# Adding the old W to each factor step with identity products on TensorE, in a chunked delta-rule attention kernel

## What was changed

For k = 0 to 4, `plus_eye` on VectorE and the tiles AI[0] to AI[4] are gone. TensorE instead puts the old W into psW with four products with the 64x64 identity (512 columns each, `start=True`, two for each parity of heads), issued after the wait for the old W and before the wait for A[k], and then accumulates A[k] times the old W onto it (`start=False`). The sixth step is as before with its AI5. The semaphore s_ai now counts one per chunk in place of six. The words "q by tokens with transposes" in the change's name have no counterpart in the diff: that part is already in the kernel before.

```diff
--- before.py
+++ after.py
@@ -242,7 +242,7 @@
         v_tm = [sb(pa, f"vt{b}", [128, 1024]) for b in range(3)]
         g_sb = sb(pa, "g_sb", [128, 1024])
         A = [sb(pa, f"A{k}", [128, 1024]) for k in range(5)]
-        AI = [sb(pa, f"AI{k}", [128, 1024]) for k in range(6)]
+        AI5 = sb(pa, "AI5", [128, 1024])
         B = [sb(pa, f"B{k}", [128, 1024]) for k in range(5)]
         W = [sb(pa, f"W{k}", [128, 1024]) for k in range(2)]
         Wf = sb(pa, "Wf", [128, 1024])
@@ -633,7 +633,7 @@
             def power_b(u, k):
                 if k == 1:
                     if u > 0:
-                        t.wait_ge(s_ai, 6 * u)
+                        t.wait_ge(s_ai, u)
                 elif k < 4:
                     t.wait_ge(s_a, 4 * u + k)
                 power(u, k - 1, A, B, psX, 64, s_pb)
@@ -644,15 +644,36 @@
                     t.wait_ge(s_w, 6 * u + k)
                 elif u > 0:
                     t.wait_ge(s_m, u)
-                t.wait_ge(s_ai, 6 * u + k + 1)
+
+                def w_old(r, h):
+                    if k == 0:
+                        return k_tm[u % 3][r:r + 64, h * 64:h * 64 + 64]
+                    return W[(k + 1) % 2][r:r + 64, hrow(h) * 64:hrow(h) * 64 + 64]
+
+                if k < 5:
+                    for par in range(2):
+                        for half in range(2):
+                            r, c = half * 64, (half if par == 0 else 1 - half) * 64
+                            if k == 0:
+                                old = k_tm[u % 3][:, :].rearrange("p (a b c) -> p b a c", a=8, b=2)[r:r + 64, par, :, :]
+                            else:
+                                old = W[(k + 1) % 2][r:r + 64, par * 512:par * 512 + 512]
+                            t.matmul(psW[c:c + 64, par * 512:par * 512 + 512], ident_bf[r:r + 64, r:r + 64], old,
+                                     start=True, stop=False, tile_position=(r, c), skip_group_check=True)
+                if k == 0:
+                    t.wait_ge(s_mask, 2 * u + 1)
+                elif k < 5:
+                    t.wait_ge(s_a, 4 * u + k)
+                else:
+                    t.wait_ge(s_ai, u + 1)
+                left = A[k] if k < 5 else AI5
                 for h in range(NH):
                     hr = hrow(h)
                     for s in range(2):
                         r, c = home(h, s, k) * 64, home(h, s, k + 1) * 64
-                        w_old = (k_tm[u % 3][r:r + 64, h * 64:h * 64 + 64] if k == 0
-                                 else W[(k + 1) % 2][r:r + 64, hr * 64:hr * 64 + 64])
-                        ins = t.matmul(psW[c:c + 64, hr * 64:hr * 64 + 64], AI[k][r:r + 64, hr * 64:hr * 64 + 64], w_old,
-                                       start=True, stop=True, tile_position=(r, c))
+                        ins = t.matmul(psW[c:c + 64, hr * 64:hr * 64 + 64], left[r:r + 64, hr * 64:hr * 64 + 64],
+                                       w_old(r, h), start=(k == 5), stop=True, tile_position=(r, c),
+                                       skip_group_check=True)
                 ins.then_inc(s_pw, 1)
 
             def state_m(e):
@@ -849,13 +870,6 @@
                     v.wait_ge(s_tx, t)
                 v.tensor_scalar(xn_tm[:], xbuf(t)[:], mv[:, 0:1], rstd[:, 1:2],
                                 ALU.subtract, ALU.mult).then_inc(s_xn, 1)
-
-            def plus_eye(u, k):
-                if k == 0:
-                    v.wait_ge(s_mask, 2 * u + 1)
-                else:
-                    v.wait_ge(s_a, 4 * u + k)
-                v.tensor_tensor(heads(AI[k][:, :]), heads(A[k][:, :]), by_mask(eye2), ALU.add).then_inc(s_ai, 1)
 
             def factor(u, k):
                 v.wait_ge(s_pw, 6 * u + k + 1)
@@ -890,16 +904,13 @@
                 state = 0 <= e < NT - 1
                 if state:
                     v.wait_ge(s_pa, 5 * e + 5)
-                    v.tensor_tensor(heads(AI[5][:, :])[:, :, 0:32], heads(psX)[:, :, 0:32],
+                    v.tensor_tensor(heads(AI5[:, :])[:, :, 0:32], heads(psX)[:, :, 0:32],
                                     eye2[:, 0:32].unsqueeze(1).broadcast_to([128, 16, 32]), ALU.add).then_inc(s_ai, 1)
                     factor(e, 4)
                 if i + 2 < NT:
                     stats(i + 2)
                 if state:
                     factor(e, 5)
-                if solve:
-                    plus_eye(u, 0)
-                    plus_eye(u, 1)
                 if state:
                     v.wait_ge(s_pm, e + 1)
                     if e > 0:
@@ -926,9 +937,7 @@
                     v.tensor_add(RHS[:, :].rearrange("p (b a c) -> p b a c", b=2, a=8),
                                  v_tm[u % 3][:, :].rearrange("p (a b c) -> p b a c", a=8, b=2),
                                  psY.rearrange("p (b a c) -> p b a c", b=2, a=8)).then_inc(s_rhs, 1)
-                    plus_eye(u, 2)
                     factor(u, 1)
-                    plus_eye(u, 3)
                 if proj:
                     v.wait_ge(s_tk, i + 1)
                     v.tensor_copy(k_fm[i % 3][:], psT).then_inc(s_kfm, 1)
@@ -949,7 +958,6 @@
                     v.tensor_copy(q_fm[i % 3], psT1).then_inc(s_qfm, 1)
                 if solve:
                     factor(u, 3)
-                    plus_eye(u, 4)
                 if ends:
                     x1_half(e, 1)
                 if i + 2 < NT:
@@ -964,7 +972,7 @@
                     prep.on(v.tensor_scalar_mul(nega[:], ab_sb[:, 0:8], -0.5))
                     prep.on(v.tensor_scalar_mul(b01[:], ab_sb[:, 8:16], 0.2))
                     v.wait_ge(s_const, NCONST)
-                    prep.on(v.tensor_copy(heads(AI[5][:, :]), by_mask(eye2)))
+                    prep.on(v.tensor_copy(heads(AI5[:, :]), by_mask(eye2)))
                     assert prep.n == PREP
                 if i == NT + 1:
                     choice_stats(v, env, 1)
```

## What the kernel has to compute

```python
def t_step(M, kv):                       # one token; M is 64x64 per sequence and head
    k_t, v_t = kv
    Mk = jnp.einsum('bhde,bhe->bhd', M, k_t)
    forget = Mk[..., :, None] * k_t[..., None, :]
    write = v_t[..., :, None] * k_t[..., None, :]
    return (M - alpha * forget + beta * write, None)

def chunk_step(M, qkv):                  # one chunk of 64 tokens, 16 heads
    qi, ki, vi = qkv
    ...
    chunk_out = attn_out + 0.1 * mem_out
    M, _ = jax.lax.scan(t_step, M, kv)   # k is normalized before
    return (M, chunk_out)
x = x + attn(layernorm(x))               # q, k, v and output projections of 1024x1024
x = x + ffn(layernorm(x))                # experts, each picks one of 16 tokens
```

## Where the time went without the edit

| | |
|---|---|
| time, median of 3 runs | 1459.55 us (1455.74 to 1460.74) |
| profiled execution: its own time, span of its slowest core | 1467.32 us, 1465.8 us |
| TensorE matmul busy | 1133.4 us, 77% |
| VectorE busy | 1143.0 us, 78% |
| ScalarE busy | 799.5 us, 55% |
| GpSimd busy | 688.3 us, 47% |
| from 400 to 800 us: TensorE / VectorE busy, granted TensorE clock | 317.4 / 346.9 us, 0.95 |

### Its profile

How to read it: one execution, slowest core, us unless ns; L and a number is a source line. 1 busy time by engine, 2 the same in 40 slices (tenths; PEclk the granted TensorE clock), 3 DMA queues, 4 the chain that set the end, 5 groups by cost and what they waited for, 6 DMA issues and landing times. The chain is left out here.

```text
span 1465.8 us, 66323 instructions; the slowest of 8 cores (1441.9 to 1465.8 us)
## 1 busy us (share of the span) xinstructions
PE 1133.4 (77%) x28010; PEld 698.6 (48%) x28256; DVE 1143.0 (78%) x1373; ACT 799.5 (55%) x1178; POOL 688.3 (47%) x564
## 2 busy tenths in 40 slices
PE   1577888778888778877788887775677679987898
PEld 0244444444444444444455444443344466644665
DVE  2279888998888988899898989877568486795766
ACT  0155555555555455555455554544349775488864
POOL 3275666766667756667657676656301000011000
PEclk9799999999999999999999999998659878777777
DMA  9822222222222212222222222113224566652847
GB/s 160 141 40 40 46 49 43 50 45 40 51 45 48 45 43 41 50 45 50 42 44 46 50 48 43 30 25 73 39 90 135 167 210 176 185 182 57 289 122 204
DMA packets 75151, 121.99 MB, mean 83 GB/s; under 512 B 13408, under 2 KB 38000, under 8 KB 74864
## 3 DMA queue, kind: packets, MB, share of 16 engines
q1 hardware_dynamic: 48128, 92.30, 20.9%
q0 software_dynamic: 26736, 25.44, 13.0%
HBM read 117.93 MB, written 41.94 MB: 109 GB/s over the span
## 5 line engine op out<-in xcount | busy, mean ns | idle before, releaser
L858 DVE TENSOR_TENSOR AI<-A,eye 128x1024 bf16<-128x1024 bf16 x155 | 282.7, 1840 | 0.0
L862 DVE CAST W<-psW 128x1024 bf16<-128x1024 f32 x155 | 188.5, 1216 | 29.0 <-PE psW L654 28.0
L410 ACT CAST A<-psXY 128x1024 bf16<-128x1024 f32 x124 | 125.5, 1012 | 140.1 <-PE psXY L609 139.9
L514 PE MATMUL psD<-wk_sb,xnf 128*128 128x512 bf16 x452 | 141.9, 455 | 38.5 <-DMA wv_sb<-wvT 13.0
L654 PE MATMUL psW<-W,AI 64*64 64x64 bf16 x4960 | 75.8, 201 | 105.5 <-DVE AI L858 80.5
L369 POOL TENSOR_TENSOR sq_sb<-kraw 128x1024 f32<-128x1024 f32 x32 | 64.2, 2005 | 196.5 <-ACT kraw L418 196.5
L414 ACT CAST B<-psXY 128x1024 bf16<-128x1024 f32 x124 | 125.9, 1016 | 44.1 <-PE psXY L609 43.9
L1144 POOL TENSOR_TENSOR psel<-permT_sb,gmask_sb 128x256 bf16<-128x256 bf16 x32 | 20.1, 629 | 261.2 <-DVE permT_sb L1376 216.8
L432 ACT CAST o_fm<-psXY 128x1024 bf16<-128x1024 f32 x32 | 32.4, 1012 | 187.0 <-PE psXY L711 187.0
L549 PE MATMUL psD<-wq_sb,xnf 128*128 128x512 bf16 x450 | 114.5, 383 | 21.8 <-issue 11.7
L582 PE MATMUL psD<-wo_sb,o_fm 128*128 128x512 bf16 x480 | 118.3, 390 | 14.4 <-issue 10.8
(11 more groups left out here) (142 smaller groups left out, 2631.9 us busy)
## 6 DMA issues: line engine op xcount, KB each, us to landing
out<-ring SPq DMA_DIRECT2D x64, 256.0 KB, 3.3
ring<-f1d SPq DMA_DIRECT2D x56, 256.0 KB, 4.1
ring<-f2d SPq DMA_DIRECT2D x56, 256.0 KB, 5.1
xy<-x SPq DMA_DIRECT2D x68, 128.0 KB, 2.4
f1d<-f1w POOLq DMA_DIRECT2D x128, 64.0 KB, 2.5
f2d<-f2w POOLq DMA_DIRECT2D x128, 64.0 KB, 2.5
x1d<-x1b SPq DMA_DIRECT2D x64, 128.0 KB, 2.9
xy<-x1d SPq DMA_DIRECT2D x32, 256.0 KB, 3.2
```

The source lines that it names most:

```text
L410: s.copy(A[k][:], src).then_inc(s_a, 1)
L514: ins = t.matmul((psD0, psD1)[hf][:, :], xn_fm[i % 2][:, kc * 128:(kc + 1) * 128], wk_sb[:, kc * 1024 + hf * 512:kc * 1024 + hf * 512 + 51 ...
L858: v.tensor_tensor(heads(AI[k][:, :]), heads(A[k][:, :]), by_mask(eye2), ALU.add).then_inc(s_ai, 1)
L862: v.tensor_copy((Wf if k == 5 else W[k % 2])[:], psW[:, 0:1024]).then_inc(s_w, 1)
```

## Expected

Phase A was taken as bound by TensorE working through its list in order. Gains of 3.8 us less 2.25 and 0.3 us gave 1.25 us a turn, 39 us over 31 turns: 1420 us, range 1393 to 1446 us.

## Measured

Run time went down by 2.8%.

The kernel now takes 1418.12 us (median of 4 runs, 1413.64 to 1440.84), against 1458.25 us of the kernel before beside it: a ratio of 0.9715 with a 95% interval of 0.968 to 0.975. That is 40.1 us, or 1.3 us for each of the 31 turns. The highest of the four, in which half of the chip ran at a granted clock of 0.80 against 0.94 in the other half, does not count in the ratio. The profiled execution took 1419.78 us.

The account below looks back on a forecast made before the run.

Parts of the forecast that it names:

- the relief of VectorE: VectorE in phase A: five adds fewer, so the copies of W come a little sooner, 0.4 us a turn gained.
- the wait and its aftermath: TensorE at the fifth factor step: the wait for A + I and most of the slowdown after it go, 3.4 us a turn.
- a new wait: Sixth factor step: normalization on VectorE meets GpSimd's operations, delaying AI5 and the copy behind it, 0.3 us a turn lost.
- TensorE runs slower behind the stall: k projection after the fifth step's stall: busy 10.7 us longer than the q projection for the same products, 0.8 us a turn.
- The price of the products: TensorE: four identity products in each of five steps, 0.45 us a step, cost 2.25 us a turn.
- the same columns in all: Four products of 512 columns match 32 of 64 columns, issued in the same alternation, so also 0.45 us a step.
- The way to the other side: Identity products don't pair, 0.9 us a step; stall moves to sixth step; turn about 1 us longer, 1490 us; slower: chance 0.08.

## Looking back

### Why the prediction was right, and where its sum was not

- **Main cause.** The change is faster because TensorE no longer waits for the add A + I of the fifth factor step. That add lasted over 5 us in nearly every turn (30 of 31), because it stood behind GpSimd's multiplications, and TensorE waited 2.5 us a turn for it. With identity products in the fifth step alone the kernel took 1402.0 us against 1450.1 us before (ratio 0.9687); in the first four steps alone, 1451.3 us (1.001); and with no identity products, but that one add reading PSUM, where it took 1.2 us, 1403.2 us (0.9671). The full change took 1418.1 us against 1458.3 us (0.9715). The kernel before was 8 us slower beside the full change than beside the other runs, so the turns compare better: 30 of them, mean of eight cores, took 935 us before, 898 us with the full change, 883 us with the fifth step alone, 934 us with the first four, and 882 us with the add from PSUM.
- **What the relief of VectorE is worth** was put at 0.4 us a turn, as earlier copies of W. No net gain of it is seen: four adds fewer and four sets of products more left the time as it was while the long wait stood, and with the wait gone they made it longer, 898 us of turns against 883 us. That is the sum of both effects; the relief alone was not run. It does shorten waits: those for copied Ws were 22.9 us in 800 on core 7 with the adds gone and 40.1 us with four of them back.
- **The gain ahead of the products was mis-sized.** The prediction booked 3.4 us a turn for the wait and its aftermath, less 0.3 us for a new wait: 3.1 us, and 3.5 us with the relief. Removing the same wait without any added product returned 1.5 us a turn in the time and 1.8 us in the turns. The wait itself was sized right (2.5 us on core 7). What failed is the step by which the wait and most of its aftermath go and only 0.3 us comes back: stops of two kinds took its place. In that run the waits for copied Ws rose from 0.45 to 1.45 us a turn. And the gaps at every 256th instruction of TensorE, where a block of instructions comes late, rose from 33 to 48 us in 780 us, although the products were the same; the long wait had hidden part of them. With the full change they are 66 us, and all gaps for which the profile shows nothing that TensorE waits for went from 1.55 to 2.9 us a turn. The gaps also bring the clock down, to 0.64 behind a gap of 2.4 us, as the wait had done (0.55), so that the aftermath went only in part: the k projection's excess over the q projection fell from 12.9 to 5.2 us in 400 us of core 7. That TensorE runs slower behind the stall, said with a "seems", is shown.
- **The new wait at the sixth step** was named with its mechanism, the normalization meeting GpSimd. With the full change it is 0.43 us a turn more than the waits for W before, against 0.3 forecast, on core 7. Moving the normalization behind GpSimd's multiplications cut it from 3.4 to 0.8 us, removed the wait and took a further 0.95 us off a turn (1388.3 us in all).
- **The price of the products, 2.25 us a turn, was mis-sized in the other direction.** The step that failed is the one from the same columns in all to the same 0.45 us. The 0.45 us of 32 products of 64 columns is the row's busy time, with the tail of the last product; from start to start such a step takes 0.25 to 0.28 us where the next follows at once. And the products do not run two at a time: four of 512 columns, one in each quarter of the array, hold TensorE for 0.22 us, 1.1 us a turn for five sets. Part of even that disappears, because other waits get shorter: the full change is 15.7 us of turns, 0.52 us a turn, behind the run that removed the same wait without products, and doubling the products cost 9 us, 0.3 us a turn.
- **The time, 1418.12 us against 1420 us forecast, is therefore luck: a sum of two errors** of about 1.3 us a turn each that cancel. Forecast were 3.1 us from the removed wait and 1.85 us for the products less the relief; by the turns it was 1.76 and 0.52 us. The difference is 1.25 us in the forecast and 1.24 us in the turns. The direction and its cause were foreseen, the size of neither term was.
- **The way to the other side** (products that don't pair, and the whole stall moving to the sixth step) did not come: products ran four at a time, and 0.9 us of wait stands at the sixth step in place of 2.5 us at the fifth.

### What to carry to other kernels

When one long wait of an in-order engine is removed, count what was hidden in its shadow before booking it as gain: the next late producer in the same list, and the engine's own gaps. Before work is moved to another engine to escape a contended operation, try the operation from another memory or at another place in the list. Here, reading one operand from PSUM cost TensorE no product and gave 1403 us in place of 1418 us, and moving the normalization gave 1388 us on top of the change. Price small products by the distance between starts of neighbouring steps in the trace, not by the busy time of a row, which holds the last product's tail. And compare runs that were timed beside different runs of the kernel before by something that both traces hold, such as the length of the turns.

### What the runs showed of the hardware

- TensorE stops for up to about 3 us at every 256th instruction of its stream, in some of the boundaries: 67 of 162 show over 0.5 us on core 7 after, 35 of 154 before (150 to 930 us). Cutting the other DMA traffic from a share of 0.25 to 0.10 lowered the total by little, from 58 to 66 us down to 51 to 62 us in 780. What sets the time of a block stays open.
- Between two GpSimd multiplications there was a pause of 0.5 us with a DMA issue (571.95 to 572.45 us in the kernel before), and the add of VectorE that had begun at 569.81 us still lasted to 575.13 us, behind the second one.

```profile
571.89 0.55 POOL L354 DMA_DIRECT2D f2d<-f2w  x1
```

- Four 64x64 products of 512 columns in the four quarters of the array take 0.22 us from their start to the next step's, 32 products of 64 columns, the same 2048 columns in all, 0.25 to 0.28 us where the next step follows at once (core 7, 200 to 950 us).
